# Key weights and three small tables loaded from ScalarE's DMA queue instead of SyncE's

## The chip, the cores and the metric

The kernel runs on one core of one Trainium2 chip. TensorE (PE) multiplies matrices, VectorE (DVE), ScalarE (ACT) and GpSimd (POOL) work on tiles of 128 partitions, and SyncE (SP) does nothing but issue DMAs. ScalarE can issue DMAs as well. The metric is the device time of one execution in microseconds (us); the kernel before took 306.49 us (median of three runs, 306.25 to 306.49).

## The reference

One transformer layer in float32 on x of shape (4, 256, 256):

```python
xn = layernorm(x)                                  # over the last axis, eps 1e-5
q, k, v = xn @ w_aq, xn @ w_ak, xn @ w_av          # 4 groups of 4 heads, 128 wide; one k and v for each group
q, k = rope(q), rope(k)                            # cos and sin tables
p = softmax(q k^T / sqrt(128), causal)
attn = sum over heads of (p v) @ w_ao
h = silu(xn @ w_gate) * (xn @ w_up)                # 1024 wide
ffn = keep_the_two_largest_of_each_four(h) @ w_down
out = x + attn + ffn
```

## The kernel before, in words

The four batch entries are worked through one after the other. For each, PE transposes the normalized x, multiplies it by the weights of keys, queries, values, gate and up, computes scores, and multiplies probabilities by values and the result by `w_ao`. Float32 products are made of three passes: every weight and activation is split into a rounded high part (`_hi`) and the rest (`_lo`), and `product` (L1003) adds hi·hi, hi·lo and lo·hi. The entries 1 to 3 run in a loop; the first one is written out by hand, since in it the weights are loaded and split as well.

Each engine has its own hand-written program, a list of steps that it does strictly in order (`first_batch`, `batch`, `after_batches` under `@block.sync`, `@block.gpsimd`, `@block.scalar`, `@block.vector`, `@block.tensor`); they meet through semaphores. All loads and stores are issued by SP. Its `first_batch` (L308) issues the identity, the x of entry 0, the key weights K_W, the three tables (cos, sin and the causal mask, L299), and then, from L313 on, the weight pieces O0_W (first group of `w_ao`), Q0_W (first group of `w_aq`), GATE0_W, UP1_W, UP0_W, Q2_W, x of entry 2, Q1_W, V_W, x of entries 1 and 3, and later pieces that wait until a buffer is free. A weight piece is 512 KB (128 partitions x 1024 float32); the x of one entry is 256 KB, the tables are 128, 128 and 64 KB, the identity 64 KB.

What becomes of a piece: ACT waits for it and writes its high part (`split_hi`, L450, in the order K_W, then the high part of the transposed x, then O0_W, Q0_W, GATE0_W, UP1_W, UP0_W, Q1_W, Q2_W, V_W). The low part of K_W, GATE0_W and V_W is made by DVE (`split_lo`, L675), that of the others by POOL (`split_lo`, L355). In the trace K_W lies in a tile called `p` and becomes `wk_hi`/`wk_lo`; O0_W lies in `heads_t` and becomes `wo_hi`/`wo_lo`; Q0_W lies in `hid` and becomes `wq_hi`/`wq_lo`; UP0_W lies in `wd` and becomes `wu_hi`/`wu_lo`.

DVE's `first_batch` (L860) waits for x of entry 0, computes mean and variance (L694 to L701), gets a root from POOL (L368), refines it, normalizes (L720, into the tile `beats`), makes `wk_lo` (L680), the low part of the transposed x (`xt_lo`, L727), copies the small tables (L854), and turns the keys (L737 to L739) as soon as PE has them. PE warms up with 18 products of zeros (L1012), transposes (L1021), and multiplies the keys once `xt_lo` and `wk_lo` are there.

Of the kernel before, what the change touches and what calls it, by code (L numbers as in the profile page):

```python
# [18 lines left out]
def layer_program(nc, x, w_aq, w_ak, w_av, w_ao, w_gate, w_up, w_down, cos, sin, identity, causal, out):  # L19
    B, T, M = x.shape  # L20
    G, H, _, D = w_aq.shape
# [20 lines left out]
    K_W, Q0_W, GATE0_W, UP0_W, V_W, Q1_W, Q2_W, O0_W, UP1_W, Q3_W, GATE1_W, O1_W, O2_W, O3_W = range(14)  # L42
# [8 lines left out]
    PLACE_OF = {K_W: IN_P1, Q0_W: IN_HID, GATE0_W: IN_WD_0, UP0_W: IN_WD_1, V_W: IN_STAGE, Q1_W: IN_INV_0,  # L51
                Q2_W: IN_INV_1, O0_W: IN_HEADS, UP1_W: IN_MAG, Q3_W: IN_STAGE, GATE1_W: IN_WD_0, O1_W: IN_STAGE,
                O2_W: IN_WD_1, O3_W: IN_STAGE}
    W_FREE = KC * H * D

    with ExitStack() as ctx:
        def sb(name, shape, dt=F32):
            return ctx.enter_context(nc.sbuf_tensor(name, shape, dt))

        def sem(name):  # L60
            return ctx.enter_context(nc.semaphore(name))
# [11 lines left out]
        cos_t, sin_t = sb("cos_t", [P, T]), sb("sin_t", [P, T])  # L73
# [40 lines left out]
        causal_t = p0[:, 0]  # L114
# [14 lines left out]
        const_loaded = sem("const_loaded")  # L129
        stage_loaded = [sem(f"stage_loaded{s}") for s in range(len(set(PLACE_OF.values())))]  # L130
# [75 lines left out]
        def by_head(k):  # L206
            return stage_as(k, "p (h k d) -> p k h d", k=KC, h=H)

        def as_rows(k):
            return stage_as(k, "p (r d) -> p r d", d=D)  # L210
# [4 lines left out]
        def by_width(k):  # L215
# [3 lines left out]
        pieces = {  # L219
            K_W: (w_ak.rearrange("g (k p) d -> p (g k) d", p=P), as_rows(K_W), by_head(K_W), wk_hi[:], wk_lo[:]),  # L220
            V_W: (w_av.rearrange("g (k p) d -> p (g k) d", p=P), as_rows(V_W), by_head(V_W), wv_hi[:], wv_lo[:]),
        }
# [8 lines left out]
        def last_in_place(k):  # L231
            return [j for j in LOADS[:LOADS.index(k)] if PLACE_OF[j] == PLACE_OF[k]]
# [32 lines left out]
        @block.sync  # L265
        def _(sp):
            def spread_inverses(it, g):
                n = it * G + g
                if isinstance(n, int) and n < 2:
                    pieces_gone(sp, (IN_INV_0, IN_INV_1)[n])  # L270
                sp.wait_ge(inv_ready, n + 1)
                sp.dma_start(inverse_rows[g % 2], row_inv_t[:, g % 2]).then_inc(inv_stored, 16)
                sp.wait_ge(inv_stored, n * 16 + 16)
                rows = inverse_rows[g % 2].rearrange("(k s) q -> k (s q)", s=BLOCK)[:, 0:TT * H * BLOCK]
                sp.dma_start(inv_row[:, g % 2], rows.unsqueeze(0).broadcast_to([P, P // BLOCK, TT * H * BLOCK])
                             ).then_inc(inv_loaded, 16)

            def store(b):
                sp.wait_ge(out_ready, b + 1)
                sp.dma_start(out_view[bass.ds(b, 1)].rearrange("b p t m -> p (b t) m"),  # L280
                             x_sb[:, bass.ds(b, 1)].rearrange("p b t m -> p (b t) m")).then_inc(out_stored, 16)

            def store_last(t):
                sp.wait_ge(last_out_ready, t + 1)
                sp.dma_start(out_view[B - 1, :, t], x_sb[:, B - 1, t]).then_inc(out_stored, 16)

            def load(k):
                source, target, _, _, _ = pieces[k]
                if last_in_place(k):
                    piece_split(sp, last_in_place(k)[-1])  # L290
                sp.dma_start(target, source).then_inc(stage_loaded[PLACE_OF[k]], 16)

            def load_x(b):
                sp.dma_start(x_sb[:, b], x_view[b]).then_inc(x_loaded[b], 16)

            def load_identity():
                sp.dma_start(ident[:], identity).then_inc(ident_loaded, 16)

            def load_tables():  # L299
                for table, source in ((cos_t[:], cos), (sin_t[:], sin), (causal_t, causal)):  # L300
                    sp.dma_start(table, source).then_inc(const_loaded, 16)

            def load_down():
                pieces_gone(sp, IN_WD_0)
                pieces_gone(sp, IN_WD_1)
                sp.dma_start(wd[:], w_down.rearrange("(a p r) m -> p a r m", a=A, r=R)).then_inc(wd_loaded, 16)

            def first_batch():  # L308
                load_identity()
                load_x(0)  # L310
                load(K_W)
                load_tables()
                load(O0_W)  # L313
                load(Q0_W)
                load(GATE0_W)
                load(UP1_W)
                load(UP0_W)
                load(Q2_W)
                load_x(2)
                load(Q1_W)  # L320
                load(V_W)
                load_x(1)
                load_x(3)
                load(GATE1_W)
                load(O2_W)
                load(Q3_W)
                load_down()
                spread_inverses(0, 0)
                load(O1_W)
                spread_inverses(0, 1)  # L330
                load(O3_W)
                spread_inverses(0, 2)

            def batch(it):
                spread_inverses(it - 1, 3)
                spread_inverses(it, 0)
                store(it - 1)
                spread_inverses(it, 1)
                spread_inverses(it, 2)

            def after_batches():
                spread_inverses(B - 1, 3)
                store_last(0)
                store_last(1)

            first_batch()
            with sp.Fori(1, B) as it:
                batch(it)
            after_batches()
            sp.wait_ge(out_stored, 16 * (B + 1))  # L350
# [98 lines left out]
        def _(act):  # L449
            def split_hi(k):  # L450
                _, _, raw, hi, _ = pieces[k]
                piece_loaded(act, k)
                act.copy(hi, raw).then_inc(act_split_hi, 1)

            def xt_high(it):
                for c in range(KC):
                    wait_count(act, pj_full, it, PJ, use_of(it, "transpose_xn") + c + 1)
                    act.copy(xt_hi[:, c], pj[c][:, 0:T]).then_inc(xt_hi_ready, 1)
# [80 lines left out]
                act.copy(q1_hi, qt[:, :, P:T]).then_inc(query_hi_ready, 1)  # L539

            def first_batch():
                split_hi(K_W)
                xt_high(0)
                split_hi(O0_W)
                split_hi(Q0_W)
                split_hi(GATE0_W)
                split_hi(UP1_W)
                split_hi(UP0_W)
                split_hi(Q1_W)
                split_hi(Q2_W)  # L550
                split_hi(V_W)
                table_of("silu_and_others")
                silu(0, 0, (0,))
                keys_high(0)
                split_hi(GATE1_W)
                silu(0, 0, (1,))
                split_hi(O2_W)
                table_of("exp_and_others")
                exponentials(0, 0)
                lay_mask(0, 1, (0,))  # L560
                p_high(0, 0, (0,))
                lay_mask(0, 1, (1,))
                p_high(0, 0, (1,))
                split_hi(Q3_W)
                values_high(0)
                exponentials(0, 1, (0,))
                lay_mask(0, 2, (0,))
                p_high(0, 0, (2,))
                exponentials(0, 1, (1,))
                table_of("silu_and_others")  # L570
                silu(0, 0, (2, 3))
                heads_high(0, 0, (0,))
                lay_mask(0, 2, (1,))
                p_high(0, 1, (0,))
                heads_high(0, 0, (1,))
                magnitudes(0, 0)
                p_high(0, 1, (1,))
                table_of("exp_and_others")
                exponentials(0, 2, (0,))
                p_high(0, 1, (2,))  # L580
                split_hi(O1_W)
                exponentials(0, 2, (1,))
                table_of("silu_and_others")
                silu(0, 1, (0,))
                lay_mask(0, 3, (0,))
                queries_high(0, 3)
                silu(0, 1, (1,))
                heads_high(0, 1, (0,))
                silu(0, 1, (2,))
                split_hi(O3_W)  # L590
                lay_mask(0, 3, (1,))
                silu(0, 1, (3,))
                magnitudes(0, 1)
                heads_high(0, 1, (1,))
                table_of("exp_and_others")
# [721 lines left out]
```

## Time and profile before

| | us |
|---|---|
| median of the runs | 306.49 |
| the profiled execution | 306.97 |
| its span, first to last instruction | 305.2 |
| PE busy | 292.0 (96%) |
| DVE busy | 246.9 (81%) |
| ACT busy | 206.3 (68%) |
| POOL busy | 147.5 (48%) |
| the one data queue's packets | 24.1% of 16 DMA engines' span |

The span runs from the first to the last instruction; 1.77 us of the profiled execution lie around it. The shares are averages over the whole span. The first 45 us, in which the weights come in, look different from the rest: the DMA engines are full there, and PE has gaps.

### The profile page before, as it was taken

The numbers are of one execution on the slowest core, as the hardware profiler recorded it, in microseconds if no ns is written. First come the engines' busy times: TensorE is split into PE (matmuls) and PEld (weight loads), VectorE is DVE, ScalarE is ACT, GpSimd is POOL, SyncE is SP. The second block draws the span as 40 slices with busy tenths as digits, with TensorE's granted clock in tenths as the row PEclk, the third lists the DMA queues.
The fourth block names the chain that finished last, engine by engine and source line by source line (L and its number), as shares of the span: only waits on it lengthen the run. The fifth ranks groups of instructions, "written<-read, shape, count | busy, mean of one in ns | idle before, by whom it ended". The sixth has DMA issues, their size and how long they took to land.

```text
span 305.2 us, 6126 instructions
## 1 busy us (share of the span) xinstructions
PE 292.0 (96%) x2109; PEld 270.5 (89%) x2109; DVE 246.9 (81%) x459; ACT 206.3 (68%) x484; POOL 147.5 (48%) x115
## 2 busy tenths in 40 slices
PE   8579899999999999999999999999999999999896
PEld 2468788999998999999999999999999999999794
DVE  3899897959979587978979677987988767997945
ACT  3789968869446877568465886668464886848441
POOL 1697998393591536035391615234292534335030
PEclk9979999999999999999999999999999999999999
DMA  7993452023030010122030020132030001120231
GB/s 218 346 311 102 168 141 81 1 71 70 5 71 2 1 55 18 39 69 62 9 71 0 0 51 20 34 71 52 19 71 0 0 25 46 34 71 26 48 71 35
DMA packets 23247, 19.72 MB, mean 65 GB/s; under 512 B 3008, under 2 KB 21952, under 8 KB 23232
## 3 DMA queue, kind: packets, MB, share of 16 engines
q1 hardware_dynamic: 23232, 19.53, 24.1%
q8 instruction: 8, 0.13, 0.2%
q14 instruction: 7, 0.06, 0.1%
HBM read 18.22 MB, written 1.31 MB: 64 GB/s over the span
## 4 chain that ended last, share of the span: by engine, by line
PE 78%; DVE 13%; DMA 6%; issue 2%; ACT 1%; POOL 0%; SPq 0%; DVEq 0%
PE banks L1005 20%; PE banks L1007 19%; PE banks L1006 19%; PE banks L1170 8%; PE banks L1121 6%; PE banks L1084 4%; DMA inv_row<-inverse_rows 3%; DMA inverse_rows<-row_inv_t 2%; DVE rot L737 1%; DVE rot L738 1%; DVE qt L739 1%; DMA x_sb<-in_L_attn_x_dram 1%; DVE p L694 1%; DVE wv_lo L680 1%; DVE neg_max L757 1%
## 5 line engine op out<-in xcount | busy, mean ns | idle before, releaser
L374 POOL TENSOR_TENSOR qt<-qt,rot 128x512 f32<-128x512 f32 x32 | 41.0, 1287 | 57.6 <-DVE qt L739 57.6
L391 POOL TENSOR_TENSOR ot_lo<-heads_t,ot_hi 128x512 fp32r<-128x512 f32 x30 | 38.6, 1288 | 40.6 <-ACT ot_hi L512 40.6
L772 DVE TENSOR_TENSOR pt_lo<-banks,pt_hi 128x512 fp32r<-128x512 f32 x48 | 32.2, 681 | 17.6 <-ACT pt_hi L505 17.6
L482 ACT ACTIVATE p<-banks,neg_max 128x256 f32<-128x256 f32 x64 | 29.7, 490 | 18.6 <-DVE neg_max L757 18.6
L1005 PE MATMUL banks<-xt_hi,wq_hi 128*128 128x256 f32 x128 | 37.1, 290 | 3.1 <-POOL wq_lo L363 2.4
L1005 PE MATMUL banks<-wo_hi,ot_hi 128*128 128x256 f32 x128 | 37.6, 294 | 0.3 <-DVE ot_lo L806 0.3
L505 ACT CAST pt_hi<-banks 128x512 fp32r<-128x512 f32 x48 | 28.3, 597 | 12.1 <-PE banks L1121 11.8
L1007 PE MATMUL banks<-xt_hi,wq_lo 128*128 128x256 f32 x128 | 36.3, 283 | 0.0
L1006 PE MATMUL banks<-xt_lo,wq_hi 128*128 128x256 f32 x128 | 36.3, 283 | 0.0
L1007 PE MATMUL banks<-wo_hi,ot_lo 128*128 128x256 f32 x128 | 35.9, 281 | 0.0
L1006 PE MATMUL banks<-wo_lo,ot_hi 128*128 128x256 f32 x128 | 35.9, 281 | 0.0
L737 DVE TENSOR_TENSOR rot<-banks,sin_t 64x512 f32<-64x512 f32 x40 | 27.7, 693 | 4.7 <-PE banks L1007 3.5
L499 ACT ACT_TABLE_LOAD x24 | 30.8, 1283 | 0.4
L1170 PE MATMUL banks<-wd,hid 128*128 128x256 f32 x128 | 29.2, 380 | 0.4 <-DVE hid L837 0.4
L1121 PE MATMUL banks<-ident,p 128*128 128x128 f32 x192 | 27.7, 273 | 1.9 <-ACT p L482 1.0
L1005 PEld LDWEIGHTS banks<-xt_hi,wq_hi 128*128 128x128 f32 x128 | 24.8, 194 | 3.9 <-POOL wq_lo L363 2.6
L512 ACT CAST ot_hi<-heads_t 128x512 fp32r<-128x512 f32 x30 | 18.5, 618 | 14.2 <-DVE heads_t L787 14.2
L738 DVE TENSOR_TENSOR rot<-banks,sin_t 64x512 f32<-64x512 f32 x40 | 27.4, 684 | 0.5
L472 ACT ACTIVATE p<-banks,neg_max 128x128 f32<-128x128 f32 x64 | 22.7, 373 | 7.3 <-DVE neg_max L753 7.2
L1170 PEld LDWEIGHTS banks<-wd,hid 128*128 128x128 f32 x128 | 23.8, 190 | 3.7 <-DVE hid L837 0.6
L524 ACT ACTIVATE hid<-banks 128x256 f32<-128x256 f32 x32 | 12.3, 384 | 20.2 <-PE banks L1007 19.9
L1005 PEld LDWEIGHTS banks<-wo_hi,ot_hi 128*128 128x128 f32 x128 | 24.1, 188 | 1.6 <-issue 0.9
(132 smaller groups left out, 934.9 us busy)
## 6 DMA issues: line engine op xcount, KB each, us to landing
inv_row<-inverse_rows SPq DMA_DIRECT2D x16, 512.0 KB, 5.0
x_sb<-in_L_attn_x_dram SPq DMA_DIRECT2D x4, 256.0 KB, 5.9
wd<-in_L_ffn_w_gate_dram SPq DMA_DIRECT2D x2, 512.0 KB, 6.0
inv_row<-in_L_attn_w_aq_dram SPq DMA_DIRECT2D x2, 512.0 KB, 8.4
wd<-in_L_ffn_w_down_dram SPq DMA_DIRECT2D x1, 1024.0 KB, 5.0
stage<-in_L_attn_w_ao_dram SPq DMA_DIRECT2D x2, 512.0 KB, 5.2
out_dram<-x_sb SPq DMA_DIRECT2D x3, 256.0 KB, 2.2
p<-in_L_attn_w_ak_dram SPq DMA_DIRECT2D x1, 512.0 KB, 4.3
```

Source lines behind the costliest of these rows:

```text
L374: pool.tensor_tensor(target, target, rot[:, i], ALU.add).then_inc(rope_done, 1)
L391: pool.tensor_tensor(ot_lo[:, t], heads_t[:, t], ot_hi[:, t].bitcast(F32), ALU.subtract).then_inc(o_ready, 1)
L482: e = act.activation(p1[:, h], s1[:, h // 2, h % 2 * T:(h % 2 + 1) * T], ACT.Exp, bias=neg_max[:, 1, h:h + 1], accum_out=row_sum[:, g % 2, ...
L499: act.preload_act_table_set(name)
L737: dve.tensor_tensor(rot[0:HALF, i], src[HALF:D], over_heads(sin_t[HALF:D], 2), ALU.mult)
L738: dve.tensor_tensor(rot[HALF:D, i], src[0:HALF], over_heads(sin_t[0:HALF], 2), ALU.mult)
L772: dve.tensor_tensor(pt_lo[:, j], tp[(5 * g + j) % 2].rearrange("p (h q) -> p h q", h=H), pt_hi[:, j].bitcast(F32), ALU.subtract).then_inc( ...
L1005: pe.matmul(out, left_hi, right_hi, start=start, stop=False, skip_group_check=shared)
L1006: pe.matmul(out, left_hi, right_lo, start=False, stop=False, skip_group_check=shared)
L1007: return pe.matmul(out, left_lo, right_hi, start=False, stop=stop, skip_group_check=shared)
L1121: last = pe.transpose(tp[(5 * g + j) % 2][:, h * P:(h + 1) * P], p[:, h], ident[:])
L1170: last = pe.matmul(acc[:, t * M:(t + 1) * M], hid[:, r, t * P:(t + 1) * P], wd[:, a, r], start=False, stop=False, skip_group_check=True)
```

## The change

The loads of K_W and of the three tables leave SP's program and are issued by ACT, as the first four instructions of its program. Sources, targets and semaphores stay the same. SP goes on from x of entry 0 straight to O0_W.

```diff
@@ SP
-            def load_tables():
-                for table, source in ((cos_t[:], cos), (sin_t[:], sin), (causal_t, causal)):
-                    sp.dma_start(table, source).then_inc(const_loaded, 16)
-
...
             def first_batch():
                 load_identity()
                 load_x(0)
-                load(K_W)
-                load_tables()
                 load(O0_W)
                 load(Q0_W)
@@ ACT
+            def load_keys_and_tables():
+                source, target, _, _, _ = pieces[K_W]
+                act.dma_start(target, source).then_inc(stage_loaded[PLACE_OF[K_W]], 16)
+                for table, origin in ((cos_t[:], cos), (sin_t[:], sin), (causal_t, causal)):
+                    act.dma_start(table, origin).then_inc(const_loaded, 16)
+
...
             def first_batch():
+                load_keys_and_tables()
                 split_hi(K_W)
                 xt_high(0)
                 split_hi(O0_W)
```

On SP, at the start of its program, four rows go (`p` from `w_ak` is K_W, `p` from causal is the mask):

```order
 L297 DMA ident<-in_identity_dram 128x128
 L294 DMA x_sb<-in_L_attn_x_dram 128x2x256
-L291 DMA p<-in_L_attn_w_ak_dram 128x8x128
-L301 DMA cos_t<-in_cos_dram 128x256
-L301 DMA sin_t<-in_sin_dram 128x256
-L301 DMA p<-in_causal_dram 128x128
 L291 DMA heads_t<-in_L_attn_w_ao_dram 128x4x256
 L291 DMA hid<-in_L_attn_w_aq_dram 128x8x128
```

O0_W (`heads_t`) now stands right behind x; nothing else on SP changes its place.

On ACT, at the start of its program (rows of the changed kernel; the lines of the unchanged steps have other numbers there):

```order
1 L451 DMA p<-in_L_attn_w_ak_dram 128x8x128
2 L453 DMA cos_t<-in_cos_dram 128x256
3 L453 DMA sin_t<-in_sin_dram 128x256
4 L453 DMA p<-in_causal_dram 128x128
5 L447 ACT_TABLE_LOAD
6 L447 CAST wk_hi<-p 128x1024
7 L458 CAST xt_hi<-banks 128x256 x2
8 L447 CAST wo_hi<-heads_t 128x1024
9 L447 CAST wq_hi<-hid 128x1024
```

Before, the table load stood first; the four issues now stand ahead of it, and the order of all that follows is as before.

## Rows read from the trace of the kernel before

**Rows 1.** Chain that ended last, 0 to 16 us: start, us, what.

```profile
1.18 2.94 DMA x_sb<-in_L_attn_x_dram
...
7.00 0.73 DVE beats L720 x2
7.74 1.20 DVE wk_lo L680 x2
8.94 0.68 DVE xt_lo L727 x2
...
11.42 0.69 DVE rot L737
```

**Rows 2.** The same chain, 30 to 60 us.

```profile
39.24 5.05 DMA inv_row<-inverse_rows
```

**Rows 3.** Windows: length, busy us of PE, PEld, DVE, ACT, POOL, PEclk, DMA, GB/s.

```profile
1.50:2.40 0.90, 0.90 (x3) 0.35 (x4) 0.00 (x0) 0.52 (x1) 0.00 (x0) 1.00 0.27 79
2.40:3.00 0.60, 0.60 (x3) 0.16 (x2) 0.00 (x0) 0.00 (x0) 0.00 (x0) 1.00 0.59 85
3.00:3.60 0.60, 0.60 (x3) 0.21 (x2) 0.00 (x0) 0.00 (x0) 0.00 (x0) 1.00 1.04 359
3.60:22.00 18.40, 13.12 (x70) 9.34 (x68) 15.22 (x31) 12.61 (x11) 12.60 (x9) 0.91 1.12 332
...
11.42:35.40 23.98, 18.36 (x122) 16.03 (x122) 23.56 (x42) 22.19 (x35) 22.34 (x16) 0.93 0.70 202
...
46.80:305.20 258.40, 254.03 (x1877) 240.05 (x1877) 208.45 (x382) 171.04 (x421) 111.59 (x87) 1.00 0.16 38
```

**Rows 4.** Timeline of SP's queue, 0 to 60 us: start, us of issuing, what.

```profile
0.74 0.39 SPq L297 DMA_DIRECT2D ident<-in_identity_dram  x1
1.18 0.42 SPq L294 DMA_DIRECT2D x_sb<-in_L_attn_x_dram  x1
1.66 0.46 SPq L291 DMA_DIRECT2D p<-in_L_attn_w_ak_dram  x1
...
3.73 0.43 SPq L291 DMA_DIRECT2D heads_t<-in_L_attn_w_ao_dram  x1
```

**Rows 5.** DMA issues, 0 to 8.4 us: count, KB, us from issue to landing.

```profile
p<-in_L_attn_w_ak_dram SPq DMA_DIRECT2D x1, 512.0 KB, 4.3
...
ident<-in_identity_dram SPq DMA_DIRECT2D x1, 64.0 KB, 1.9
p<-in_causal_dram SPq DMA_DIRECT2D x1, 64.0 KB, 4.2
```

**Rows 6.** Timeline of ACT: start, us, operation, in brackets the idle time before it.

```profile
5.95 1.04 ACT L453 CAST wk_hi<-p 128x1024 fp32r<-128x1024 f32 x1 [3.93 <-DMA p<-in_L_attn_w_ak_dram]
8.33 0.65 ACT L458 CAST xt_hi<-banks 128x256 fp32r<-128x256 f32 x2 [1.33 <-PE banks L1021]
8.99 1.05 ACT L453 CAST wo_hi<-heads_t 128x1024 fp32r<-128x1024 f32 x1
10.76 1.05 ACT L453 CAST wq_hi<-hid 128x1024 fp32r<-128x1024 f32 x1 [0.72 <-DMA hid<-in_L_attn_w_aq_dram]
...
16.02 2.11 ACT L453 CAST wu_hi<-wd 128x1024 fp32r<-128x1024 f32 x1
...
23.78 0.39 ACT L524 ACTIVATE hid<-banks 128x256 f32<-128x256 f32 x1 [0.34 <-PE banks L1007]
```

**Rows 7.** Timeline of POOL, 10 to 22 us.

```profile
10.12 2.40 POOL L360 TENSOR_TENSOR wo_lo<-heads_t,wo_hi 128x1024 fp32r<-128x1024 f32 x1 [3.94 <-ACT wo_hi L453]
12.49 2.49 POOL L363 TENSOR_TENSOR wq_lo<-hid,wq_hi 128x512 fp32r<-128x512 f32 x2
14.95 3.27 POOL L374 TENSOR_TENSOR kt<-kt,rot 128x512 f32<-128x512 f32 x2
18.20 3.75 POOL L363 TENSOR_TENSOR wu_lo<-wd,wu_hi 128x512 fp32r<-128x512 f32 x2
```

**Rows 8.** Timeline of DVE, GATE0_W's low part.

```profile
15.56 3.54 DVE L680 TENSOR_TENSOR wg_lo<-wd,wg_hi 128x512 fp32r<-128x512 f32 x2
```

## The prediction

> **What bounds the kernel now.** I read the windows first, to see which part of the span can give anything. From 46.80 us to the end PE is busy for 254.03 of 258.40 us [rows 3]: from there on the time is PE's work, and a change in the loads can only move the point at which this stretch begins. So the question is what sets the first 46 us. The chain of waits, read next, starts with the x of entry 0: its DMA is issued at 1.18 and holds the chain for 2.94 us, to 4.12. From there the chain is DVE's: statistics and root, normalization from 7.00, the low part of the key weights from 7.74, the low part of x to 9.62, and after PE's first keys the turning of the keys from 11.42 [rows 1]. From there DVE hardly pauses: 23.56 of 23.98 us busy up to 35.40 [rows 3]. Later the chain passes through the two DMAs that spread the inverse row sums, the second from 39.24 for 5.05 us [rows 2], and then it is PE. No weight piece and no table stands in this chain. What does stand at its head is x, and the change touches what flows beside x.
>
> The windows also show the state of the DMA engines. Up to 2.40 us their share is 0.27, to 3.00 it is 0.59 at 85 GB/s, then 1.04 at 359 GB/s, and from 3.60 to 22.00 it is 1.12 at 332 GB/s [rows 3]. They are full for 18 us: whichever queue a piece is issued from, its bytes go through the same full engines.
>
> **The change part by part.** *Four issues leave SP.* O0_W is issued at 3.73, K_W at 1.66 [rows 4], so SP saves 2.07 us and O0_W and all behind it are issued that much earlier. They land earlier by less, as the engines are full from 3.00 on. What can be filled is the unused share before: 0.90 x 0.73 + 0.60 x 0.41 = 0.90 us [rows 3]. So every later piece lands at most about 0.9 us earlier. What that is worth depends on who waits. ACT waits 0.72 us for Q0_W, but O0_W's high part begins at 8.99 right behind the high part of x (8.33 + 0.65 = 8.98), which comes out of the chain through x and not out of a load [rows 6]. POOL makes O0_W's low part from 10.12, and only then, at 12.49, Q0_W's, though Q0_W's high part was there at 10.76 + 1.05 = 11.81: 0.68 us of slack already [rows 6, 7]. Next, POOL's key sums end at 14.95 + 3.27 = 18.22, and UP0_W's high part, which POOL needs then, ends at 18.13 [rows 6, 7]; earlier would be no help, as POOL runs without a pause from 10.12 to 21.95. GATE0_W's low part stands on DVE at 15.56, in its place behind the keys [rows 8]. And when ACT reaches its first gate product at 23.78 it waits for PE in any case, 0.34 us [rows 6]. So ACT gets up to 0.9 us ahead and has it taken back at the latest there. I put the earlier pieces at nothing; what hides them is POOL, and if POOL were not the cover the whole 0.9 us could come through.
>
> By the Trainium skill (DMA: Bandwidth & Descriptors, section "Issuing engines are not separate DMA queues"), issuing from several engines saves only the sequencer's time to issue, since all DMAs run on the same 16 engines. The share of 1.12 in this trace agrees.
>
> *K_W and the tables on ACT.* K_W's high part ends at 5.95 + 1.04 = 6.99 and DVE takes it up at 7.74 [rows 1, 6]: 0.75 us of slack now. K_W is issued some 0.9 us earlier than before, in the place where the table load started. It shares the engines with x and then with O0_W, and by the flow below its last byte comes near 4.5 instead of 5.4 us; nothing waits for it. The tables are issued before 3.73 and land at most 4.2 us later, by 7.9; DVE wants them behind 9.62 [rows 1, 4, 5]. With 213 KB of K_W and 328 KB of tables left at 3.00 us and as many bytes of SP's beside them, 1.08 MB at 332 GB/s put them near 6.8. The four issues took SP 2.07 us, and ACT idles 3.93 us ahead of K_W's high part [rows 4, 6], so they are covered with 1.9 us to spare, and with about 0.9 us if K_W lands that much earlier. Cost nothing; without that cover up to 2.07 us, less the 0.75 us.
>
> *x gets a companion.* This is the term that counts. Before, only 64 KB of identity stood ahead of x, and K_W behind it in one queue. Now K_W is issued at about 0.74, 0.44 us ahead of x's 1.18 [rows 4]. No row shows two queues at once, so I bound it. Flow before: 0.90 x 79 + 0.60 x 85 = 122 KB had moved by 3.00 [rows 3]; 65.5 KB of these are the identity, so x had 262 - 57 = 205 KB left, which at 359 GB/s take 0.57 us: last byte near 3.57, seen at 4.12. Into the unused 0.90 us go about 0.90 x 345 = 311 KB of K_W, so at 3.00 K_W has 524 - 311 = 213 KB left, enough to contend to x's end. If the queues share by bytes, x's 205 KB take twice as long: +0.57. If they take rows in turn, x has rows of 1024 bytes (256 float32) and K_W of 512 (128 float32), x gets two thirds: 0.57 x 1.5 = 0.86, +0.29. Upper end: all of K_W goes first, to 3.00 + 213/359 = 3.59, then all 262 KB of x in 0.73 us, to 4.32, and with its slow first stretch (51 KB in 0.60 us where 359 GB/s would move 215 KB, a loss of 0.46 us) to 4.78: +0.75 to +1.2. Lower end: K_W's earlier flow takes that slow stretch away and costs x nothing: -0.46. I take rows in turn, +0.29, which is also the middle between no contention and equal bytes.
>
> *The sum.* Behind x the chain has no slack: DVE's steps stand end to end to 9.62, PE's keys follow, DVE is full to 35.40, POOL's steps hang on the same x, and PE is full from 46.80. So x's delay goes through one for one. The profiled execution takes 306.97 us (span 305.2 and 1.77 around it); with +0.29 it would be 307.26. It lies 0.48 above the median, so against the runs: 306.49 + 0.29 = **306.8 us**. What a measurement of this kernel can tell from no change is 0.2%, 0.61 us, that is 305.88 to 307.10.
>
> **The rivals.** *K_W drives x back.* The engines take long stretches of K_W, which has the earlier issue, before they turn to x. For it: K_W has twice the bytes and a start of 0.44 us. Against: x has a queue of its own in which only 64 KB stand ahead. Price +0.75 to +1.2: 307.2 to 307.7, middle 307.5. It decides once x takes over 2.94 + 0.61 = 3.55 us from issue to landing.
>
> By the Trainium skill (DMA: Bandwidth & Descriptors, section "Queues, rings and completion order"), an engine goes round the queues that have work and takes a packet, some 9 to 17 descriptors, from one before it turns to the next. x has 256 rows, 16 on each engine, so one or two packets; each waiting behind one of K_W's of 9 to 17 rows of 512 bytes (74 to 139 KB over 16 engines, 0.2 to 0.4 us at 359 GB/s) gives as an estimate +0.2 to +0.8. No row here shows it; it lies between the forecast and this rival.
>
> *The clock of PE falls during the keys.* From 3.60 to 22.00 the mean granted clock is 0.91, that is 18.4 x 0.09 / 0.5 = 3.3 us at the lower of the levels 1.2 and 2.4 GHz [rows 3]. If x comes later, PE pauses longer between its warm-up and the keys. Now the first key bank fits between 9.62 and 11.42 [rows 1]; at half the clock these at most 1.8 us would double: with +0.29, up to 308.6. Against: the pause grows by only 0.3 us.
>
> *The lead of the pieces comes through.* x is not held back, and POOL or DVE gain the 0.9 us because what I read as order was a wait for bytes: 305.6. For it: ACT stands idle for loads, 3.93 and 0.72 us [rows 6]. Against: POOL has no gap from 10.12 on in which a piece could be taken sooner [rows 7].
>
> **How the numbers follow.** Forecast, x delayed by -0.46 to +0.6: 0.65, with a range of its own of 306.0 to 307.1. K_W drives x back: 0.20. The clock: 0.05. The lead comes through: 0.10. Faster by over 0.2%: the last case, 0.10. Within: 0.65. Slower: 0.20 + 0.05 = 0.25. The range for 8 in 10 takes the forecast whole and most of K_W's case, and reaches toward the lead: 305.9 to 307.6.
>
> **What would show it.** In the changed profile: x's DMA takes about 3.2 us from issue instead of 2.94, and DVE's statistics begin near 4.4. The starts of normalization, of the keys' turning and of POOL's first low part are later by the same amount, and so is the start of the stretch full of PE. O0_W and Q0_W land up to 0.9 us earlier, ACT's idle times for loads shrink, and POOL's sequence from O0_W's low part on keeps its distances. K_W's high part starts near 5.0. I am wrong if x lands no later and the time still changes, if the chain passes through a weight piece or a table, if a shift at 11.42 is gone by 46.80, or if PE's clock falls at another place.

## The result and the profile after

The changed kernel takes 309.98 us, median of 4 runs (309.44 to 310.12), the kernel before 306.49 (306.25 to 306.68): a ratio of 1.0099 with a 95% interval of 1.0079 to 1.0119 (the quotient of the two medians, 1.0114, lies inside it). It is 1% slower. The forecast was 306.8 us in a range of 305.9 to 307.6; the time lies 2.4 us above the upper end. The profiled execution of the changed kernel takes 309.85 us with a span of 308.0, against 306.97 and 305.2: 2.88 us more.

The chain of waits of the changed kernel, start, us and what, shows where these begin:

```profile
1.19 4.79 DMA x_sb<-in_L_attn_x_dram
...
8.86 0.73 DVE beats L721 x2
9.60 1.20 DVE wk_lo L681 x2
10.80 0.68 DVE xt_lo L728 x2
11.52 0.49 PE banks L1006
...
14.47 0.69 DVE rot L738
...
38.02 0.22 DVE row_inv_t L767
...
42.32 5.01 DMA inv_row<-inverse_rows
```

The issue of x has not moved (1.19), but its DMA takes 4.79 us instead of 2.94 [rows 1]. Up to the end of x's low part every step is later by the same 1.86 us: normalization 8.86 after 7.00, the low part of the keys 9.60 after 7.74, that of x 10.80 after 8.94. Then there is a second step. From the end of `xt_lo` to `rot`, in which PE forms the first bank of keys, it was 11.42 - 9.62 = 1.80 us [rows 1]; now it is 14.47 - 11.48 = 2.99, 1.19 more. So `rot` begins 3.05 us later. From there nearly all of it stays: the second spread DMA starts at 42.32 after 39.24 [rows 2], 3.08 later, and the span is 2.8 longer.

**The first step, 1.86 us.** Windows of the changed kernel, in the columns of [rows 3]:

```profile
1.50:2.40 0.90, 0.90 (x3) 0.35 (x4) 0.00 (x0) 0.00 (x0) 0.00 (x0) 1.00 0.38 109
2.40:3.00 0.60, 0.60 (x3) 0.16 (x2) 0.00 (x0) 0.17 (x1) 0.00 (x0) 1.00 0.69 138
3.00:3.60 0.60, 0.60 (x3) 0.22 (x2) 0.00 (x0) 0.60 (x1) 0.00 (x0) 1.00 0.93 261
...
11.42:14.47 3.05, 2.95 (x14) 2.95 (x15) 0.45 (x5) 3.05 (x3) 2.61 (x2) 0.54 1.09 359
```

More moves early than before (109 GB/s after 79, 138 after 85), but from 3.00 to 3.60 less (261 after 359, at a share of 0.93). Whose bytes they are is shown by the DMA view of single stretches: packets, MB and share of each queue (q1 is SP's, q10 ACT's), for 1.5 to 2.4, 2.4 to 3.0, 3.0 to 3.6, 3.6 to 4.2 and 4.2 to 4.8 us:

```profile
q1 hardware_dynamic: 113, 0.05, 20.8%
q10 hardware_dynamic: 88, 0.05, 17.3%
...
q10 hardware_dynamic: 149, 0.08, 65.2%
q1 hardware_dynamic: 16, 0.01, 4.0%
...
q10 hardware_dynamic: 294, 0.15, 89.5%
q1 hardware_dynamic: 15, 0.01, 3.6%
...
q10 hardware_dynamic: 388, 0.20, 108.6%
q1 hardware_dynamic: 7, 0.01, 3.4%
...
q1 hardware_dynamic: 168, 0.17, 79.8%
q10 hardware_dynamic: 124, 0.06, 33.0%
```

K_W has 1024 rows of 512 bytes. By 4.2 us, 88 + 149 + 294 + 388 = 919 of them are through. SP's queue has moved 113 + 16 + 15 + 7 = 151 rows, of which the identity is 128: 23 of x's 256. Only when K_W is nearly drained does x flow. It had a queue of its own, and it waited for another queue's piece as if it stood behind it. From 3.60 to 4.20 the engines are full, at a share of 1.12, and still only 7 rows of SP's queue move.

**The second step, 1.19 us.** PE's timeline of the changed kernel: start, us, operation, in brackets the idle time before it.

```profile
9.74 0.63 PE L1022 MATMUL banks<-ident,beats 128*128 128x128 f32 x4 [2.60 <-DVE beats L721]
11.52 0.49 PE L1006 MATMUL banks<-xt_hi,wk_hi 128*128 128x256 f32 x1 [1.15 <-DVE xt_lo L728]
11.80 0.42 PE L1007 MATMUL banks<-xt_lo,wk_hi 128*128 128x256 f32 x1
12.02 0.41 PE L1008 MATMUL banks<-xt_hi,wk_lo 128*128 128x256 f32 x1
```

A product for the keys now starts every 0.21 us (0.11 in the kernel before). The window above grants a clock of 0.54 from 11.42 to 14.47, so nearly all of it is at 1.2 GHz. Before, the first bank fell into 9.60 to 11.42, with a granted clock of 1.00. The same rows show what PE did ahead of it: its warm-up ends at 7.14 us (7.61 before), x comes later, and PE stands idle for 2.60 us ahead of the transposes, where it was 0.27. The products of the gate and up weights meet the lower clock too (0.57 from 24.8 to 28.6, 1.00 before), and the mean clock of the execution is 0.989 after 0.994.

By the Trainium skill (TensorE: Matmul & The Clock Gate, section "HAM oscillation — how this bites in real kernels"), waits of PE for a DMA between stretches of products let the clock fall, and the products behind the wait start at half rate. The pause of 2.60 us and the 0.54 behind it agree, and so does the kernel before, where PE waits 2.37 us ahead of the query products and the clock is 0.50 from 17 to 19 us. One experiment below does not: with x ahead of the identity PE waits 2.21 us right ahead of the keys, and they run at 1.00.

**What the early pieces did.** ACT's and POOL's timelines of the changed kernel:

```profile
5.34 1.05 ACT L447 CAST wk_hi<-p 128x1024 fp32r<-128x1024 f32 x1 [1.22 <-DMA p<-in_L_attn_w_ak_dram]
...
26.98 0.39 ACT L524 ACTIVATE hid<-banks 128x256 f32<-128x256 f32 x1 [3.98 <-PE banks L1008]
...
11.86 2.39 POOL L354 TENSOR_TENSOR wo_lo<-heads_t,wo_hi 128x1024 fp32r<-128x1024 f32 x1 [3.82 <-ACT wo_hi L447]
14.20 2.54 POOL L357 TENSOR_TENSOR wq_lo<-hid,wq_hi 128x512 fp32r<-128x512 f32 x2
...
18.77 2.02 POOL L368 TENSOR_TENSOR kt<-kt,rot 128x512 f32<-128x512 f32 x1 [0.79 <-DVE kt L740]
```

K_W's high part starts at 5.34 after 5.95 and is of no use, as x is what comes last. POOL starts its weight parts at 11.86 and 14.20, after 10.12 and 12.49 [rows 7]: the same distance, 1.7 us later, because they hang on x through the high part of O0_W. Then the keys' lower clock reaches POOL too: it waits 0.79 us for DVE ahead of its second key sum, and makes the low part of UP0_W from 20.76 after 18.20 [rows 7], 2.56 us later. ACT has no wait for a load left there, and waits 3.98 us for PE at the first gate product (0.34 before [rows 6]). The lead is taken back at the place that the prediction named.

### The profile page after: what moved, and what is told of

Read it like the earlier page. It is cut to its first block, busy times and chain, and to the rows that moved or that the text cites. A ratio compares the mean times of both kernels' runs of the same rounds, so it can differ in the third digit from the quotient of the medians.

```text
span 308.0 us, 6126 instructions
## 1 busy us (share of the span) xinstructions
PE 293.1 (95%) x2109; PEld 272.1 (88%) x2109; DVE 246.6 (80%) x459; ACT 206.0 (67%) x484; POOL 147.6 (48%) x115
## 3 DMA queue, kind: packets, MB, share of 16 engines
HBM read 18.22 MB, written 1.31 MB: 63 GB/s over the span
## 4 chain that ended last, share of the span: by engine, by line
PE 84%; DVE 7%; DMA 4%; POOL 2%; issue 1%; SPq 0%; DVEq 0%
PE banks L1006 22%; PE banks L1008 21%; PE banks L1007 21%; PE banks L1171 9%; PE banks L1122 6%; PE banks L1085 4%; DMA inv_row<-inverse_rows 2%; DMA x_sb<-in_L_attn_x_dram 2%; DMA inverse_rows<-row_inv_t 1%; POOL wu_lo L357 1%; PE banks L1107 1%; DVE rot L739 1%; DVE rot L738 1%; DVE qt L740 1%; POOL kt L368 1%
## 5 line engine op out<-in xcount | busy, mean ns | idle before, releaser
L1008 PE MATMUL banks<-xt_hi,wq_lo 128*128 128x256 f32 x128 | 35.5, 277 | 0.0
L1007 PE MATMUL banks<-xt_lo,wq_hi 128*128 128x256 f32 x128 | 35.5, 277 | 0.0
L1006 PEld LDWEIGHTS banks<-xt_hi,wq_hi 128*128 128x128 f32 x128 | 24.1, 188 | 1.7 <-POOL wq_lo L357 1.0
```

What stands on the lines that cost most here:

```text
L1006: pe.matmul(out, left_hi, right_hi, start=start, stop=False, skip_group_check=shared)
L1007: pe.matmul(out, left_hi, right_lo, start=False, stop=False, skip_group_check=shared)
L1008: return pe.matmul(out, left_lo, right_hi, start=False, stop=stop, skip_group_check=shared)
```

## The experiments

They ran on other chips than the first result, each beside runs of the kernel before. There that kernel itself spread from 306.3 to 309.1 us, with medians of 307.41 to 307.87. So no time is compared across chips: what counts is the ratio to the kernel before on the same chip, and the trace. All runs in one table; the steps are starts in us, "x" is DVE's first step on it:

| kernel | x issued | x | K_W's high part | rot | ratio (95%) |
|---|---|---|---|---|---|
| before | 1.18 | 4.14 | 5.95 | 11.42 | 1 |
| changed | 1.19 | 6.00 | 5.34 | 14.47 | 1.0099 (1.0079 to 1.0119) |
| changed, again | 1.19 | 5.85 | 5.21 | 14.41 | 1.0067 (1.0042 to 1.0092) |
| K_W in ACT's queue, behind x | 1.19 | 3.99 | 7.47 | 15.27 | 1.0070 (1.0048 to 1.0092) |
| the same, POOL behind the copies | 1.19 | 4.47 | 7.12 | 12.46 | 1.0028 (1.0004 to 1.0052) |
| only the tables on ACT, first | 1.19 | 4.86 | 6.93 | 12.15 | 1.0052 (1.0016 to 1.0087) |
| only the tables on ACT, behind x | 1.19 | 5.12 | 7.42 | 12.93 | 1.0030 (1.0002 to 1.0059) |
| one queue, K_W ahead of x | 1.66 | 6.41 | 5.65 | 14.96 | 1.0100 (1.0059 to 1.0141) |
| one queue, x ahead of the identity | 0.74 | 3.69 | 7.24 | 12.09 | 1.0012 (0.9999 to 1.0026) |
| changed, warm-up of 29 | 1.19 | 6.02 | 5.03 | 13.77 | 1.0118 (1.0096 to 1.0141) |
| changed, warm-up of 24 | 1.19 | 6.27 | 5.16 | 14.83 | 1.0082 (1.0050 to 1.0113) |
| before, x issued by ACT | 0.74 | 4.11 | 5.88 | 11.42 | 0.9971 (0.9956 to 0.9986) |
| the same, again | 0.74 | 4.01 | 5.78 | 11.28 | 0.9969 (0.9954 to 0.9985) |
| before, again | 1.19 | 4.02 | 6.08 | 11.34 | 0.9999 (0.9978 to 1.0020) |

### K_W in ACT's queue, but issued behind x

The theory is that x is late because K_W is issued ahead of it; the rival is that a second queue with work in it slows x in any order. ACT waits until DVE's opening fills are done, so that its four issues begin at 1.41, 0.22 us behind x:

```diff
             def load_keys_and_tables():
+                act.wait_ge(warm_ready, 1)
                 source, target, _, _, _ = pieces[K_W]
```

> The changed kernel, but ACT waits for a fill of DVE (done at 1.37 us) before it issues K_W and the tables, so K_W is issued at about 1.45 us, 0.25 us behind x (1.19) instead of 0.45 ahead of it; everything else as changed. Theory ORDER (the two queues are served in the order of issue, x stood behind all of K_W): x lands 2.9 to 3.1 us after its issue, as in the kernel before, the keys run at full clock, 306.2 to 306.8 us. Rival SHARING (the engines take rows of both queues in turn while both have some): x lands 3.2 to 3.6 us after its issue, 306.8 to 307.4 us. Rival SECOND QUEUE (a queue on ACT slows the loads whatever the order): as changed, x 4.5 us or more, 309 us or more.

DVE's timeline, two rows of POOL's, the chain's row of K_W, and the queues from 3.0 to 3.6 us:

```profile
3.99 0.75 DVE L696 BATCH_NORM_STATS2 p<-x_sb 128x6 f32<-128x256 f32 x2 [2.61 <-DMA x_sb<-in_L_attn_x_dram]
8.55 1.29 DVE L682 TENSOR_TENSOR wk_lo<-p,wk_hi 128x512 fp32r<-128x512 f32 x2 [0.96 <-ACT wk_hi L447]
10.43 2.34 DVE L858 CAST ident_b<-ident 128x128 bf16<-128x128 f32 x1
12.69 1.32 DVE L859 COPY mask<-p 128x128 f32<-128x128 f32 x1
13.93 1.31 DVE L860 CAST causal_b<-p 128x128 bf16<-128x128 f32 x1
...
10.27 2.41 POOL L354 TENSOR_TENSOR wo_lo<-heads_t,wo_hi 128x1024 fp32r<-128x1024 f32 x1 [4.25 <-ACT wo_hi L447]
12.63 2.52 POOL L357 TENSOR_TENSOR wq_lo<-hid,wq_hi 128x512 fp32r<-128x512 f32 x2
...
1.41 6.04 DMA p<-in_L_attn_w_ak_dram
...
q1 hardware_dynamic: 126, 0.11, 62.1%
q10 hardware_dynamic: 134, 0.07, 38.2%
```

For x the theory holds: it lands as early as in the kernel before (3.99), although both queues have work and move about as many rows from 3.0 to 3.6. A second queue by itself costs x nothing here. The time is no better, for two reasons that neither theory had named. K_W now takes 6.04 us, DVE waits 0.96 us for its high part, and the low part of x ends at 10.52 after 9.62. Then DVE's three small copies, 0.22 us each before and in the changed kernel, take 2.34, 1.32 and 1.31 us. Each ends some 0.1 us after one of POOL's operations: at 12.77, 14.01 and 15.24, where POOL's first ends at 12.68 and the two that follow fill 12.63 to 15.15, so the first of these ends near 13.89. DVE comes to `rot` at 15.27. This asks for a test of its own, below.

### Only the tables on ACT

K_W stays on SP behind x; ACT issues the three tables first, at 0.74.

```diff
                 load_x(0)
+                load(K_W)
                 load(O0_W)
...
             def load_keys_and_tables():
-                source, target, _, _, _ = pieces[K_W]
-                act.dma_start(target, source).then_inc(stage_loaded[PLACE_OF[K_W]], 16)
                 for table, origin in ((cos_t[:], cos), (sin_t[:], sin), (causal_t, causal)):
```

> Half of the change: the three tables are issued by ACT (cos at 0.74, sin near 1.3), K_W by SP behind x as before. ORDER: only cos (128 KB, some 0.37 us at 350 GB/s) and perhaps sin stand ahead of x, so x lands 3.2 to 3.8 us after its issue; 306.8 to 307.5 us if PE's clock holds in the keys. SHARING: x 3.0 to 3.3 us, 306.5 to 306.9 us. SECOND QUEUE: x 4.5 us or more, 309 us or more.

x is 0.72 us later (4.86) and `rot` 0.73 (12.15), in one piece: the clock is not lower in the first keys (granted 1.00 from 9.60 to 14.47) and falls later, to a mean of 0.84 from 14.47 to 35.40. So the tables hold x up as well, by less than K_W's 512 KB. Of their 320 KB only cos (128 KB, at 0.74) is issued clearly ahead of x; sin goes out at 1.18, beside it, and the mask at 1.66, behind it. The ratio, 1.0052, lies above what 0.73 us make (1.0024), but its interval holds that.

### Both in one queue, K_W ahead of x

No second queue at all: the kernel before, with two lines exchanged.

```diff
                 load_identity()
-                load_x(0)
                 load(K_W)
+                load_x(0)
                 load_tables()
```

> The kernel before, all loads on SP, with K_W issued ahead of x (x issued at about 1.65 us behind 512 KB). If the loss is x's lateness alone, whichever queue K_W is on: x lands near 5.5 to 6.0 us, PE's clock falls in the keys, 309.2 to 310.2 us. If it is the second queue that costs: x near 5.5, yet the time stays 1 us or more below the changed kernel's, under 309.0 us.

The chain and DVE's timeline:

```profile
1.66 4.72 DMA x_sb<-in_L_attn_x_dram
...
6.41 0.75 DVE L694 BATCH_NORM_STATS2 p<-x_sb 128x6 f32<-128x256 f32 x2 [5.03 <-DMA x_sb<-in_L_attn_x_dram]
14.96 0.69 DVE L737 TENSOR_TENSOR rot<-banks,sin_t 64x512 f32<-64x512 f32 x1 [2.69 <-PE banks L1007]
```

Behind K_W in the same queue x takes 4.72 us, behind K_W in another queue 4.79; counted from the issue of K_W it lands after 5.19 us here and after 5.24 in the changed kernel. At 6.38 that is later than the 5.5 to 6.0 us expected of this run. The ratio is 1.010 in both, and here too the clock is lower in the keys (0.55 from 11.42 to 14.47). This is the clearest of the runs: what the change costs, the order costs without any second queue, and the second queue gave x no lane of its own.

### The clock: a longer warm-up

If the second step is PE's clock, it goes when PE has no pause ahead of the keys. The warm-up of the changed kernel is lengthened from 18 products to 29, later to 24:

```diff
-                warm_up(18)
+                warm_up(29)
```

> The changed kernel with 29 instead of 18 warm-up products on PE, so that PE has no pause before the transposes at 9.74 us; the loads are as changed. Theory CLOCK (of the 3.5 us, x's 1.86 us go through one for one and the rest is the lower clock in the keys): x lands 4.8 us after its issue, the keys' first bank takes 1.7 us instead of 2.9, the keys' turning begins near 13.3 instead of 14.47, and the time is 308.2 to 308.9 us. Rival NO CLOCK (the lower clock is hidden, and more than x's delay goes through for another reason): 309.5 to 310.1 us.

DVE's timeline with 29:

```profile
11.22 0.76 DVE L728 TENSOR_TENSOR xt_lo<-banks,xt_hi 128x256 fp32r<-128x256 f32 x2 [0.40 <-ACT xt_hi L458]
...
13.77 0.69 DVE L738 TENSOR_TENSOR rot<-banks,sin_t 64x512 f32<-64x512 f32 x1 [1.39 <-PE banks L1008]
```

In the trace the step is gone: from the end of `xt_lo`, 11.98, to `rot` it is 1.79 us as in the kernel before, at a granted clock of 1.00. The 29 products run to 10.56, too long, so that the transposes wait and `rot` wins 0.70 us of the 1.19. But the ratio is no better (1.0118). The execution in the trace is the fastest of its four, 309.99 us at a mean clock of 0.994; the other three take 310.90 to 311.07 at 0.989, and where their second stretch of lower clock lies no trace shows. As a proof in time this missed; it shows the step and not its price over the whole kernel.

> The changed kernel with 24 warm-up products of PE instead of 18: they should end near 9.3 us, just ahead of the transposes at 9.74, where 29 ran on to 10.56 and pushed the transposes back by 0.66 us. CLOCK (x's 1.86 us goes through one for one, the rest of the loss is the lower clock in the keys): the keys' first bank in 1.7 us, the keys' turning near 13.3 us instead of 14.47, span 306.6 to 307.2, and 0.8 to 1.5 us less than the changed kernel beside it. NO CLOCK (the lower clock is hidden): within 0.4 us of the changed kernel.

PE's timeline with 24:

```profile
10.01 0.63 PE L1022 MATMUL banks<-ident,beats 128*128 128x128 f32 x4 [1.72 <-DVE beats L721]
```

The warm-up ends at 8.30, x comes at 6.27, a pause of 1.72 us is left, and the keys meet the lower clock as before (0.50 from 11.42 to 14.47). The run did not make the condition that it was to test, so it says nothing on the price.

### The copies behind POOL's operation

The second puzzle of the first experiment: are DVE's copies held by POOL's running operation, or are the tables late? POOL waits until the copies are done:

```diff
             def load_keys_and_tables():
+                act.wait_ge(warm_ready, 1)
                 source, target, _, _, _ = pieces[K_W]
...
                 inverse_root(0)
+                pool.wait_ge(const_ready, 1)
                 split_lo(O0_W)
```

> As the run with K_W and the tables issued behind x, but POOL begins its first low part only after DVE's three table copies. In that run the copies took 2.34, 1.32 and 1.31 us instead of 0.22 each, and each ended right after one of POOL's operations. Theory LOCK (a copy of DVE that meets a running POOL operation is held until that one ends): the copies take 0.2 us each again if the tables are there by 10.4, the keys' turning begins at 11.9 to 12.5 us instead of 15.27, and the time falls by 1 to 3 us against that run, to 306.8 to 308.4 us on a chip where the kernel before takes 306.5. Rival LATE TABLES (the copies were long because they waited for the tables' bytes): the copies' end stays at 13 us or later, no gain.

DVE's and POOL's timelines:

```profile
10.08 0.22 DVE L859 CAST ident_b<-ident 128x128 bf16<-128x128 f32 x1
...
10.35 0.22 DVE L861 CAST causal_b<-p 128x128 bf16<-128x128 f32 x1
12.46 0.69 DVE L740 TENSOR_TENSOR rot<-banks,sin_t 64x512 f32<-64x512 f32 x1 [1.90 <-PE banks L1010]
...
10.64 2.40 POOL L354 TENSOR_TENSOR wo_lo<-heads_t,wo_hi 128x1024 fp32r<-128x1024 f32 x1 [4.13 <-DVE causal_b L861]
```

The copies take 0.22 us again and follow the low part of x at once, so the tables are there by then: it was POOL's operation that held them. The trace of the first experiment agrees: its last table, issued at 3.00, landed 6.7 us later, at 9.70, before the first copy began at 10.43. `rot` begins 2.81 us earlier than without the wait (0.34 of it because K_W came earlier in this execution), and the ratio falls from 1.0070 to 1.0028.

By the Trainium skill (SBUF — State Buffer, section "Who interferes with whom"), copies and casts of DVE can need a pair of ports that GpSimd's operations hold whole, and the issue order says who waits. The three times of the copies agree. In the kernel before they end at 10.01 and POOL starts at 10.12 [rows 7]: 0.1 us kept the two apart.

### Only the tables on ACT, behind x

If the order were all, x would be as early as in the kernel before once the tables are issued behind it, at 1.41.

```diff
                 load_x(0)
+                load(K_W)
                 load(O0_W)
...
             def load_keys_and_tables():
-                source, target, _, _, _ = pieces[K_W]
-                act.dma_start(target, source).then_inc(stage_loaded[PLACE_OF[K_W]], 16)
+                act.wait_ge(warm_ready, 1)
                 for table, origin in ((cos_t[:], cos), (sin_t[:], sin), (causal_t, causal)):
```

> K_W on SP behind x as before, only the three tables on ACT, issued behind x (near 1.45 us). Tests what the lead of the weight pieces is worth when x is not held back: O0_W is issued at 2.17 instead of 3.73. Theory ORDER with the lead worth nothing: x lands 2.8 to 3.0 us after issue, K_W by 6.6 us, POOL's first low part begins within 0.3 us of 10.12, and the time is within 0.6 us of the kernel before. Rival LEAD: POOL's and DVE's steps come up to 0.9 us earlier and the time is 0.6 to 1.0 us below it.

A miss: x took 3.91 us from its issue and DVE began at 5.12, later than with the tables ahead of it (4.86). Both queues move rows here (124 of SP's and 60 of ACT's from 3.0 to 3.6, then 169 and 78), and x shares its tail with the tables. In the three kernels in which ACT's pieces are issued 0.22 us behind x, x took 2.80, 3.28 and 3.91 us; the first two have the same loads, so half a microsecond of this is spread between executions. So "what is issued first flows first" holds in these runs for K_W with a lead of 0.45 us; with the tables, or with a small lead, the queues share, and the order of issue does not tell x's time.

### x first

Two kernels move x forward. In one queue, x goes ahead of the identity:

```diff
-                load_identity()
                 load_x(0)
+                load_identity()
```

> The kernel before, all loads on SP, with x of entry 0 issued ahead of the identity (0.74 instead of 1.18 us). If the time hangs on x at the head of the chain: x lands at 3.6 to 3.8 us instead of 4.12, each step up to the stretch full of PE comes about 0.44 us earlier, and the time is 0.2 to 0.6 us below the kernel before. Rival (something else beside x sets the start, for instance a fixed wait of PE or the identity): x lands earlier and the keys' turning stays at 11.4 us; no change.

DVE's timeline:

```profile
3.69 0.75 DVE L694 BATCH_NORM_STATS2 p<-x_sb 128x6 f32<-128x256 f32 x2 [2.31 <-DMA x_sb<-in_L_attn_x_dram]
...
8.33 1.29 DVE L680 TENSOR_TENSOR wk_lo<-p,wk_hi 128x512 fp32r<-128x512 f32 x2 [1.05 <-ACT wk_hi L453]
...
12.09 0.69 DVE L737 TENSOR_TENSOR rot<-banks,sin_t 64x512 f32<-64x512 f32 x1 [1.39 <-PE banks L1007]
```

x is 0.45 us earlier, K_W later (its high part starts at 7.24), DVE waits 1.05 us for it, and `rot` is 0.67 us later. The gain was in the trace and was lost at the next operand: the head needs x and K_W, and K_W had only 0.75 us of slack. Why K_W, issued only 0.09 us later than before, took 5.5 us instead of 4.3 [rows 5] is not shown.

In the other, ACT issues x of entry 0 at 0.74, beside SP's identity, and SP goes on with K_W at 1.19:

```diff
@@ SP
                 load_identity()
-                load_x(0)
                 load(K_W)
@@ ACT
             def first_batch():
+                act.dma_start(x_sb[:, 0], x_view[0]).then_inc(x_loaded[0], 16)
                 split_hi(K_W)
```

> The kernel before with x of entry 0 alone on ACT's queue, at 0.74 us; SP goes on with the identity at 0.74 and K_W at about 1.19. ORDER (what is issued first flows first, whichever queue): x lands 2.9 to 3.2 us after issue, at 3.6 to 3.9 us; 0.2 to 0.5 us below the kernel before. SHARING (rows of K_W in turn with x's once both flow): x at 4.0 to 4.6 us; no gain, or up to 0.5 us slower.

DVE's timeline, and the queues from 3.0 to 3.6 us:

```profile
4.11 0.75 DVE L694 BATCH_NORM_STATS2 p<-x_sb 128x6 f32<-128x256 f32 x2 [2.74 <-DMA x_sb<-in_L_attn_x_dram]
...
q10 hardware_dynamic: 131, 0.12, 57.4%
q1 hardware_dynamic: 188, 0.10, 52.9%
```

x has a lead of 0.45 us, as K_W had in the changed kernel, but does not shut K_W out: the two share from 3.0 on. So the lead by itself is not what does it. Whether it is K_W's size or its place on ACT's queue is not separated, as no run issues K_W from SP ahead of an x on ACT; that SP's queue moves 188 rows beside ACT's 131 here speaks against a plain preference for ACT's. x lands no earlier than in the kernel before (4.11 after 4.14). Still its ratio is 0.9971, below one. So it was run again with the kernel before beside it as a run of its own, and in an earlier batch the changed kernel was repeated as well.

> The kernel before with x of entry 0 alone on ACT's queue, once more and beside the kernel before, whose trace is now at hand. If the gain is one of the loads: ratio 0.995 to 0.999, and against the trace of the kernel before on this chip x or K_W lands earlier and the last spread of inverse sums is issued earlier by the gain. If the first result was this chip's spread: 0.999 to 1.002, and no step earlier.

> The kernel before itself, to have its trace beside those of this chip, on which its runs spread over 306.3 to 309.1 us. A ratio of 1.000 within 0.002. If the spread comes from the point at which PE's clock falls, the trace shows x landing near 4.1 us again and every step to the keys' turning at 11.4 as in the first trace; if it comes from the loads, x or K_W lands later by 0.3 us or more.

> The changed kernel once more, beside the next three on one chip. Both theories of the clock and of the order expect the ratio measured first, 1.008 to 1.012, x landing near 6.0 us and the lower clock in the keys; a ratio under 1.006 would say that the first measurement held something of its chip.

The gain repeats: 0.9969 (0.9954 to 0.9985), where the kernel before against itself gives 0.9999 (0.9978 to 1.0020). By these ratios this version beats the kernel before by 0.3%, and with it the changed one. Where the gain comes from is open. SP's queue rows of the last spread of inverse sums, first in the kernel before (again), then with x on ACT (again):

```profile
290.54 0.33 SPq L272 DMA_DIRECT2D inverse_rows<-row_inv_t  x1
```

```profile
290.75 0.33 SPq L272 DMA_DIRECT2D inverse_rows<-row_inv_t  x1
```

In these two executions the faster version is not ahead. What differs is the spread of the times: 12 runs from 306.34 to 307.53 with x on ACT, 12 from 306.24 to 308.81 for the kernel before. Its slower executions are missing, and no trace of one of them was taken. Their mean clocks are on record and explain a part: 7 of the 35 executions of the kernel before on this chip have 0.989 and take 307.83 to 308.96 us, and none of the 12 with x on ACT has. But 7 others of the kernel before take over 308 us at 0.994, so the clock is not the whole of it.

The changed kernel's repetition gives 1.0067 (1.0042 to 1.0092), the first result 1.0099 (1.0079 to 1.0119); the intervals overlap, but the second lies below the 1.008 that was expected. 0.67% of its neighbours' 307.62 us is 2.1 us, where the first result has 3.5. Its trace repeats both steps: x at 5.85, `rot` at 14.41, a granted clock of 0.50 from 11.42 to 14.47. But that trace is of the slowest of its 8 executions, at a mean clock of 0.989. Over the two results 7 executions of the changed kernel have 0.989 and 5 have 0.994; on this second chip those at 0.994 take 308.76 to 309.29 us, and three of the four at 0.989 take 310.67 to 310.99. No execution at 0.994 was traced, so how much of the second step is in it is not shown.

## Why the prediction was wrong, point by point

**The step that failed: "x gets a companion".** The prediction took it that x's rows and K_W's take turns, +0.29 us, because x has a queue of its own. It measured +1.86. The rows of the two queues did not take turns: 919 of K_W's 1024 rows went ahead of all but some 23 of x's 256, and x took 4.79 us, as much as behind K_W in one queue (4.72). Three further traces with the same loads (changed again, warm-up of 29 and of 24) agree: SP's queue gets 46, 31 and 40 rows from 2.4 to 4.2 us beside 910 to 926 of ACT's. The prediction's own test said that the rival decides once x takes over 3.55 us, and so it does: "K_W drives x back" (0.20) is what happened.

**The upper bound was too low as well.** It let all of K_W go first and reached +1.2. It supposed that K_W fills the unused engines up to 3.00 and then flows at 359 GB/s, and so ends at 3.59. But K_W's flow had a slow start like the others: shares of 0.38, 0.69 and 0.93 up to 3.60, and 105 of its rows came after 4.2. An unused share of the engines was read as room that a second issuer could fill; it was the start-up of the loads, which is there for whatever is issued first: from 1.50 to 2.40 the share is 0.27 to 0.46 in every trace here. The slow first stretch was charged to x, not to K_W.

By the Trainium skill (DMA: Bandwidth & Descriptors, section "Queues, rings and completion order"), an engine goes round the queues packet by packet, from which the prediction had worked out +0.2 to +0.8 as an estimate. The 1.86 measured here decides against that estimate. The same section says that SP's and ACT's queues have no descriptor generator of their own. If both queues' rows come out of a shared one in order of issue, x behind K_W would take the same time in one queue and in two. The 4.72 and 4.79 us here agree, but no run looked at the generator, and the sharing behind small leads, and of an x on ACT with K_W, is not explained by order alone.

**The clock was priced well and placed wrong.** Its rival was bounded by the 1.8 us of the first key bank; it cost 1.19. The error was to treat it as a case of its own (0.05), beside K_W's: the pause ahead of the lower clock grew by 2.33 us, of which 1.86 is x's delay itself (the warm-up ended 0.47 earlier for the rest). One of its signs of being wrong, a clock that falls at another place, came true. In the runs, PE's idle time ahead of the transposes and the clock of the keys go together in nearly every kernel: with 2.60, 2.70 and 2.96 us (changed, again, one queue with K_W first) and with 1.72, 1.75 and 1.31 (warm-up of 24, tables behind x, POOL behind the copies) the keys met 1.2 GHz; with 0.41 or less (before, K_W behind x, warm-up of 29, x first, x by ACT) they didn't; and with 1.41 (tables alone) they didn't either, so the pause alone doesn't decide it. The two cases were not exclusive, and their sum, 1.86 + 1.19 = 3.05 us at `rot`, lies where no case of the prediction reached. The two highest cases together, 1.2 + 1.8, come near it.

**What held.** In the profiled executions the delay goes through nearly one for one: 3.05 us at `rot`, 2.87 at the transposition of the inverse sums (38.02 after 35.15), 2.99 at the last spread (294.19 after 291.20), 2.88 in the time of the profiled execution. The medians differ by 3.49, as the profiled execution of the kernel before lay 0.48 above its median and that of the changed kernel 0.13 below. The early pieces are worth nothing: O0_W lands 0.67 us earlier (1.66 + 6.6 after 3.73 + 5.2), and ACT's lead is taken back at the first gate product. POOL's sequence keeps its distances only up to the key sums; from there the chain runs through POOL and PE's gate products for a while, but DVE, busy for nearly all of that time, waits only 0.15 us for PE at 33.66. K_W's and the tables' place on ACT costs nothing by itself, and the chain passes through none of them, though the last table lands at 8.75 (2.35 + 6.4) and not by 7.9. The rival that the lead comes through did not occur.

## What to carry to other kernels

A DMA that stands at the head of the chain can be held up by a larger one issued earlier on another engine just as by one ahead of it in its own queue. It need not be: an x on ACT with the same lead shared with K_W. So check the order of issue over all queues together, and do not read a low share of the DMA engines in the first microseconds as free room. When an operand that ends a wait of PE comes later, ask at once what the longer pause does to the granted clock; in most kernels here the two came together, so they are not rivals with chances of their own. And when a load is moved ahead, look for the second operand of the same step: here x gained 0.45 us and K_W, with 0.75 us of slack, took back more.

## What the runs showed of the hardware that was not expected

- Two queues on the same engines: with 512 KB issued on ACT 0.45 us ahead of 256 KB on SP, SP's queue got 38 of 869 packets from 2.4 to 4.2 us, and 31 to 46 of some 950 in three further traces. The other way round, with the 256 KB 0.45 us ahead, the two shared (131 and 188 packets from 3.0 to 3.6).
- DVE's copy of 128x128 took 2.34, 1.32 and 1.31 us beside POOL's elementwise operations, and 0.22 when POOL waited.
- PE's lower clock meets whatever runs then: the query products in the kernel before, the keys and the gate products in the changed kernel. A stretch at 1.2 GHz cost 1.19 us on the chain in the keys, and in the kernel with POOL behind the copies 0.48 (10.18 to 12.46, after 1.80), as the first bank was only partly within it.
